# Attention and routed experts: loop products in plain fp32, scores one unit ahead, routing tables and zero rows earlier

## The diff under test

The products of queries, keys, values, up projection and gate become plain fp32 matmuls; their high and low parts, and the VectorE, ScalarE and GpSimd instructions that made these in the loop, go. The prefix sums stay fp32r. The up products move from a bank of their own to the two shared banks, and ScalarE's GELU reads them there. The bank set free becomes a third one for scores, and TensorE makes the scores of a unit two slots earlier than VectorE handles them; it waits for the ReLU that last read the same bank. The tables of the third part are made at the end of the second, and the zero rows are stored earlier: five of 21 stores at the loop's start, eight after the loop, eight among the first blocks.

```diff
 def scores_at(s):
+    return s if s < 2 else unit_at(s, -2)
+
+
+def threshold_at(s):
     return unit_at(s, 0)

+Z_BANK = tuple(u % 3 if u < 12 else u % 2 for u in range(UNITS))
+
+
+def z_before(u):
+
+    return next(v for v in range(u - 1, u - 1 - UNITS, -1) if Z_BANK[v % UNITS] == Z_BANK[u])
-SHARED = {2: [("q", 1, "h")], 3: [("mean2", 0, "f")], 4: [("k", 1, "h")], 5: [("var2", 0, "f")],
-          6: [("v", (0, 0, 1), "h")], 7: [("spread2", 0, "f")], 8: [("v", (0, 1, 1), "h")], 9: [("logits", 0, "f")],
-          10: [("q", 2, "h")], 11: [("xrow", 0, "f")], 12: [("k", 2, "h")], 13: [("mean", 0, "n")],
-          15: [("prefix", 0, "f"), ("v", (1, 0, 1), "h")], 16: [("q", 3, "h")], 17: [("var", 0, "n"), ("v", (1, 1, 1), "h")],
-          18: [("k", 3, "h")], 19: [("spread", 0, "n")],
-          22: [("v", (0, 0, 0), "n")], 24: [("v", (0, 1, 0), "n")], 26: [("q", 0, "n")],
-          28: [("k", 0, "n")], 29: [("v", (1, 0, 0), "n")], 31: [("v", (1, 1, 0), "n")], 33: [("base", 0, "f")]}
-UP_AT = {9: 0, 11: 1, 14: 2, 16: 3, 19: 4, 21: 5, 24: 6, 26: 7}
+SHARED = {2: [("q", 1, "h")], 3: [("mean2", 0, "f"), ("k", 1, "h")], 5: [("var2", 0, "f")],
+          6: [("v", (0, 0, 1), "h")], 7: [("spread2", 0, "f")], 8: [("v", (0, 1, 1), "h")],
+          9: [("up", 0, "f"), ("logits", 0, "f")], 10: [("q", 2, "h")], 11: [("xrow", 0, "f")],
+          12: [("k", 2, "h"), ("up", 1, "f")], 13: [("mean", 0, "n")], 14: [("up", 2, "f")],
+          15: [("prefix", 0, "f"), ("v", (1, 0, 1), "h")], 16: [("q", 3, "h"), ("up", 3, "f")],
+          17: [("var", 0, "n"), ("v", (1, 1, 1), "h")], 18: [("k", 3, "h"), ("up", 4, "f")], 19: [("spread", 0, "n")],
+          22: [("v", (0, 0, 0), "n"), ("up", 5, "f")], 24: [("v", (0, 1, 0), "n"), ("up", 6, "f")],
+          26: [("q", 0, "n"), ("up", 7, "f")], 28: [("k", 0, "n")], 29: [("v", (1, 0, 0), "n")],
+          31: [("v", (1, 1, 0), "n")], 33: [("base", 0, "f")]}
+UP_AT = {s: arg for s, v in SHARED.items() for what, arg, _ in v if what == "up"}
...
-        wqk_hi, wqk_lo = sbuf("wqk_hi", [P, 1024], F32R), sbuf("wqk_lo", [P, 1024], F32R)
-        wvo_hi, wvo_lo = sbuf("wvo_hi", [P, 1024], F32R), sbuf("wvo_lo", [P, 1024], F32R)
-        gate_hi, gate_lo = sbuf("gate_hi", [P, NEXP], F32R), sbuf("gate_lo", [P, NEXP], F32R)
+        wqk, wvo = sbuf("wqk", [P, 1024]), sbuf("wvo", [P, 1024])
...
-            ew_hi, ew_lo = sb("ew_hi", [P, NSH * FF], F32R), sb("ew_lo", [P, NSH * FF], F32R)
+            ew_up = sb("ew_up", [P, NSH * FF])
             ew_dn = sb("ew_dn", [P, NSH * FF])
             wst = [sb(f"wst{i}", [P, FF]) for i in range(2)]
             wpack = [sb(f"wpack{i}", [P, 2 * FF], F32R) for i in range(2)]
-            x1_hi, x1_lo = sb("x1_hi", [P, NT], F32R), sb("x1_lo", [P, NT], F32R)
-            x2f = sb("x2f", [P, NT])
-            x2_hi, x2_lo = sb("x2_hi", [P, NT], F32R), sb("x2_lo", [P, NT], F32R)
+            x1, x2f = sb("x1", [P, NT]), sb("x2f", [P, NT])
             k_full = [sb(f"k_full{r}", [P, NT]) for r in range(4)]
             q_only = [[sb(f"q_only{j}{r}", [P, NT]) for r in range(4)] for j in range(2)]
...
-            z = banks[0:2]
+            z = (banks[0], banks[1], banks[6])
             at = banks[2]
             y = banks[3]
             shb = banks[4:6]
-            up = banks[6]
...
                 if what == "logits":
-                    pe.wait_ge(x2_done, body.at(1, f=1))
+                    wait_read(pe, body, use_of(body, "spread2", 0))
                     for c in range(4):
                         cols = slice(c * IC, (c + 1) * IC)
-                        last = three(sh[0:IC, c * NEXP:(c + 1) * NEXP], x2_hi[:, cols], x2_lo[:, cols],
-                                     gate_hi[:], gate_lo[:])
+                        last = nc.tensor.matmul(sh[0:IC, c * NEXP:(c + 1) * NEXP], x2f[:, cols], gate_raw[:],
+                                                start=True, stop=True)
+                elif what == "up":
+                    if arg == 0:
+                        wait_read(pe, body, use_of(body, "spread2", 0))
+                        if body.i is None and body.nf == 0:
+                            pe.wait_ge(up_loaded, 16 * NSH)
+                    cols = slice(arg * P, (arg + 1) * P)
+                    last = nc.tensor.matmul(sh[:, 0:NT], ew_up[:, cols], x2f[:], start=True, stop=True)
...
                 elif what in "qk":
                     cols = slice((what == "k") * 512 + arg * P, (what == "k") * 512 + (arg + 1) * P)
-                    last = three(sh[:, 0:NT], wqk_hi[:, cols], wqk_lo[:, cols], x1_hi[:], x1_lo[:])
+                    last = nc.tensor.matmul(sh[:, 0:NT], wqk[:, cols], x1[:], start=True, stop=True)
...
-                    last = three(sh[0:IC, :], x1_hi[:, rows], x1_lo[:, rows], wvo_hi[:, cols], wvo_lo[:, cols])
+                    last = nc.tensor.matmul(sh[0:IC, :], x1[:, rows], wvo[:, cols], start=True, stop=True)
...
             def pe_scores(pe, body, u, count):

                 p, b, j = head_of(u)
-                wait(pe, relu_done, count(u - 1, UNITS))
+                wait(pe, relu_done, count(z_before(u) + 1, UNITS))
...
                     q0 = b * TP + c * IC
-                    last = nc.tensor.matmul(z[u % 2][0:NI[c], c * TP:(c + 1) * TP], q_only[j][p][:, q0:q0 + NI[c]],
+                    last = nc.tensor.matmul(z[Z_BANK[u]][0:NI[c], c * TP:(c + 1) * TP], q_only[j][p][:, q0:q0 + NI[c]],
                                             k_full[p][:, b * TP:(b + 1) * TP], start=True, stop=True)
                 last.then_inc(z_done, 1)
...
-            def pe_up(pe, body, d):
-
-                cols = slice(d * P, (d + 1) * P)
-                if d == 0:
-                    pe.wait_ge(x2_done, body.at(1, f=1))
-                    if body.i is None and body.nf == 0:
-                        pe.wait_ge(w_lo_done, NSH)
-                wait(pe, gelu_done, body.at(d, f=SBLOCKS))
...
-                pe.wait_ge(gelu_done, body.at(d + 1, f=SBLOCKS))
+                wait_read(pe, body, use_of(body, "up", d))
...
+                elif what == "up":
+                    act.wait_ge(sh_done, sh_at(body, k + 1))
+                    nc.scalar.activation(g_raw[arg % 2][:], sh[:, 0:NT], ACT.Gelu,
+                                         bias=up_bias[:, arg:arg + 1]).then_inc(free, 1)
...
                 elif what == "spread":
                     dve.wait_ge(sh_done, done)
-                    nc.vector.tensor_tensor(xc[:], xc[:], sh[:, 0:NT], ALU.mult)
-                    dve.drain()
-                    nc.vector.tensor_copy(x1_hi[:], xc[:])
-                    dve.drain()
-                    nc.vector.tensor_tensor(x1_lo[:], xc[:], x1_hi[:].bitcast(F32), ALU.subtract).then_inc(free, 1)
+                    nc.vector.tensor_tensor(x1[:], xc[:], sh[:, 0:NT], ALU.mult).then_inc(free, 1)
                 elif what == "spread2":
                     dve.wait_ge(sh_done, done)
                     nc.vector.tensor_tensor(x2f[:], xc[:], sh[:, 0:NT], ALU.mult).then_inc(free, 1)
-                    dve.drain()
-                    nc.vector.tensor_copy(x2_hi[:], x2f[:])
-                    dve.drain()
-                    nc.vector.tensor_tensor(x2_lo[:], x2f[:], x2_hi[:].bitcast(F32), ALU.subtract).then_inc(x2_done, 1)

             def softmax(dve, body):
...
-                    if body.h and scores_at(s) is not None:
-                        threshold(dve, scores_at(s), newton, this_group(body))
+                    if body.h and threshold_at(s) is not None:
+                        threshold(dve, threshold_at(s), newton, this_group(body))
...
+            def tables(dve):
+                nc.vector.tensor_copy(tails[:], runb[0:1, :]).then_inc(tails_made, 1)
+                nc.vector.memset(plus[:], 1.0)
+                dve.drain()
+                nc.vector.memset(plus[:, 0:NEXP + 1:NEXP], 0.0)
+                ...
+                nc.vector.tensor_copy(table_i[:], table_f[:].rearrange("p a k b -> p (a k b)"))
+                nc.vector.drain().then_inc(tabled, 1)
...
                 @block.sync
                 def _(sp):
+                    for k in range(TOP):
+                        sp.dma_start(slots_of(bins, (k * REGIONS + NEXP) * CAP), zero).then_inc(spare_zeroed, 16)
+                    for r in range(RING):
+                        sp.dma_start(slots_of(out, r * BLK), zero[:, :, 0:P]).then_inc(spare_zeroed, 16)
                     sp.dma_start(wext.rearrange("e p c -> p e c"), ext[:]).then_inc(ext_stored, 16)
...
                     either(sp, rows, lambda: (bodies(sp, lambda b, nw: sp_body(sp, b), 1, True),
                                               sp.wait_ge(base_stored, 32 * G)))
+                    sp.wait_ge(spare_zeroed, 16 * (TOP + RING))
+                    sp.wait_ge(tails_made, 1)
+                    for q in range(NEXP):
+                        tail = sp.value_load(tails[0:1, q:q + 1], min_val=0, max_val=TOP * REGIONS * CAP - BLK)
```

(93 more changed lines are left out.)

107 lines of the change are left out of this document (18 added, 89 removed).

## The program it belongs to

```python
h = tok(x, ...)                                   # [64, 221, 128]
n = layernorm(h)
q, k, v = split(n @ W_qkv)                        # 8 heads of 64
attn = sparsemax(einsum('bhid,bhjd->bhij', q, k) * SCALE)
h = h + (attn @ v) @ W_out + b_out
t = layernorm(h)
shared = sum_n gelu(t @ sw1[n].T + sb1[n]) @ sw2[n].T + sb2[n]
probs = softmax(t @ gate_w.T + gate_b)            # 8 experts
cw = probs where among the top 2, else 0
routed = sum_e cw[:, e] * (gelu(t @ rw1[e].T + rb1[e]) @ rw2[e].T + rb2[e])
h = h + shared + routed
```

## The kernel as it stood

| what | value |
|---|---|
| time, median of three | 3231.39 us (3230.75 to 3234.77) |
| profiled execution: time, span | 3241.22 us, 3239.5 us |
| TensorE (PE) busy | 2877.7 us, 89% |
| VectorE (DVE) busy | 1994.2 us, 62% |
| ScalarE (ACT) busy | 1621.9 us, 50% |
| GpSimd (POOL) busy | 879.3 us, 27% |
| VectorE, first MAX8 of a threshold (L1003) | 369.8 us idle before it, most of it (350.4 us) released by the scores (L756) |
| mean granted TensorE clock | 0.957 of full speed |

### Profiler output for the unedited kernel

One profiled execution on the slowest core, in us unless ns is written; L12 is line 12 of the kernel. 1 busy time (PEld: TensorE's weight loads), 2 busy tenths in 40 slices (PEclk: granted clock), 3 DMA queues, 4 the chain that ended last, 5 costly groups with the idle time before them and its releaser, 6 DMA issues. The chain is left out here.

```text
span 3239.5 us, 54775 instructions
## 1 busy us (share of the span) xinstructions
PE 2877.7 (89%) x14948; PEld 2367.9 (73%) x14948; DVE 1994.2 (62%) x7433; ACT 1621.9 (50%) x3238; POOL 879.3 (27%) x770
## 2 busy tenths in 40 slices
PE   7999688999999889999998898999898974999997
PEld 5888577777777777777777777777777753777775
DVE  3321677777777777777777777777777752322332
ACT  2210455555555555555555555555555542555554
POOL 0000111111221111112211111122111132887887
PEclk9999899999999999999999999999999986999999
DMA  5321400000000000000000000000000005889997
GB/s 168 127 103 63 141 20 25 16 15 16 17 20 16 16 23 16 15 16 18 20 16 19 20 15 15 16 19 18 16 21 18 13 19 170 211 210 213 214 210 150
DMA packets 145338, 200.25 MB, mean 62 GB/s; under 512 B 45808, under 2 KB 120944, under 8 KB 145136
## 3 DMA queue, kind: packets, MB, share of 16 engines
q1 hardware_dynamic: 80960, 164.06, 16.6%
q0 software_dynamic: 62592, 34.19, 7.2%
q10 hardware_dynamic: 1584, 0.15, 0.0%
HBM read 140.27 MB, written 59.94 MB: 62 GB/s over the span
## 5 line engine op out<-in xcount | busy, mean ns | idle before, releaser
L855 ACT ACTIVATE a<-bank,ntau 111x221 f32<-111x221 f32 (+1 forms) x1024 | 400.0, 443 | 621.2 <-DVE ntau L1019 613.5
L1003 DVE MAX8 cand<-bank 111x8 f32<-111x221 f32 (+1 forms) x1024 | 352.8, 386 | 369.8 <-PE bank L756 350.4
L802 PE MATMUL bank<-at_full,v_full 111*128 111x222 f32 (+1 forms) x2048 | 515.6, 375 | 70.4 <-ACT at_full L876 69.9
L756 PE MATMUL bank<-k_full,q_only 128*111 128x222 f32 (+1 forms) x2048 | 501.1, 369 | 2.7 <-ACT a L855 2.7
L802 PEld LDWEIGHTS bank<-at_full,v_full 111*128 111x128 f32 (+1 forms) x2048 | 366.7, 195 | 177.6 <-ACT at_full L876 160.7
L1496 POOL DMA_INDIRECT out_T<-yrow,ids x264 | 407.0, 1542 | 156.1 <-issue 83.8
L756 PEld LDWEIGHTS bank<-k_full,q_only 128*111 128x111 f32 (+1 forms) x2048 | 375.7, 184 | 41.2 <-issue 11.8
L1006 DVE MATCH_REPLACE8 z_rest<-cand,bank 111x221 f32<-111x221 f32 (+1 forms) x1024 | 379.8, 379 | 0.0
L876 ACT ACTIVATE at_full<-bank 111x442 f32<-111x442 f32 x512 | 275.4, 538 | 204.5 <-PE bank L788 203.4
L1101 POOL DMA_INDIRECT bins<-xrow,slot_i x256 | 353.1, 1379 | 86.9 <-issue 74.9
L1010 DVE MAX8 cand<-z_rest 111x8 f32<-111x221 f32 (+1 forms) x1024 | 349.0, 383 | 37.6
(11 more groups left out here) (199 smaller groups left out, 5184.5 us busy)
## 6 DMA issues: line engine op xcount, KB each, us to landing
wb<-wblk SPq DMA_DIRECT2D x88, 768.0 KB
raw<-in_xT SPq DMA_DIRECT2D x32, 792.0 KB, 5.5
xr<-bins SPq DMA_DIRECT2D x88, 216.0 KB, 2.7
h_scratch<-stage SPq DMA_DIRECT2D x8, 888.0 KB, 4.9
h_next<-h_scratch SPq DMA_DIRECT2D x32, 222.0 KB, 6.7
h_res<-h_scratch SPq DMA_DIRECT2D x32, 222.0 KB, 2.5
out_T<-brow SPq DMA_DIRECT2D x32, 222.0 KB
wblk<-wpack SPq DMA_DIRECT2D x9, 512.0 KB, 2.9
```

Of the source, the lines that this page charges most:

```text
L756: last = nc.tensor.matmul(z[u % 2][0:NI[c], c * TP:(c + 1) * TP], q_only[j][p][:, q0:q0 + NI[c]], k_full[p][:, b * TP:(b + 1) * TP], start ...
L802: last = nc.tensor.matmul(y[:, b * TP:(b + 1) * TP], v_full[0:n, b, jc, cols], at_full[u % 2][0:n, jc, :], start=u == 0 and jc == 0, stop= ...
L855: last = nc.scalar.activation(a[u % 2][0:NI[c], c, 0:T], z[u % 2][0:NI[c], c * TP:c * TP + T], ACT.Relu, bias=ntau[0:NI[c], u, c:c + 1])
L1003: nc.vector.max(cd[0:NI[c], c, 0:8], zu[0:NI[c], c * TP:c * TP + T])
```

## Measured

Run time went down by 3.0%.

| | before | after |
|---|---|---|
| time, median | 3231.07 us (3229.00 to 3234.77) | 3133.12 us (3130.58 to 3136.94) |
| ratio, 95% interval | 1 | 0.9697 (0.9680 to 0.9713) |
| span of the profiled execution | 3239.5 us | 3133.1 us |
| TensorE busy | 2877.7 us, 89% | 2930.2 us, 94% |
| VectorE busy | 1994.2 us, 62% | 1933.5 us, 62% |

The kernel became 3% faster, 98 us. The length of a group can be read from the mean of h_next, which TensorE makes once a group: the row of that product gives the first and last start of its 32 rounds, 31 groups apart. First the row of the kernel before, then that of the kernel after (count: shortest, median and longest in ns; then first and last start in us).

The account below looks back on a forecast made before the run. TensorE was taken to set the pace in the loop over 32 groups. 3231 + 113 (plain products) - 138 (waits) - 20 (smaller waits) - 22 (zero stores) = 3164, stated as 3165 us; range 3090 to 3270 us.

Parts of the forecast that it names:

- main reason: Loop over 32 groups: scores one unit earlier start the threshold and ReLU chain earlier, cutting TensorE's waiting.
- 4.9 us were forecast: TensorE's waits in the loop: 4.3 us a group, 138 us, expected to go, plus 20 us of smaller waits.
- 3.5 us were forecast: TensorE work added in each loop group by plain fp32 query, key, up and value products: 3.5 us.
- two waits nearly vanish: Loop: TensorE's waits for copied attention and the sum ahead of the last transposes nearly all go, 3.3 us a group.
- the wait for the squares at the group's boundary: Loop: longer matmuls and two fewer VectorE copies should fill about 1.0 us a group of this TensorE wait.
- Smaller waits: TensorE waits of the same kind as the larger ones, estimated to save 20 us more.
- the matmuls follow one another without gaps inside a group: Loop over 32 groups: TensorE sets the pace, its matmuls gapless inside a group while VectorE mostly waits for scores.
- 113 us for plain fp32: Loop: 16 products at 0.14 us and eight value products at 0.16 us more add 113 us over 32 groups.
- 22 us were forecast: Between loop and routed experts: taking SyncE's 21 zero stores off the path saves 22 us.
- The forecast's rival: Loop: up products in shared banks wait for ScalarE's eviction, eating the early scores' gain: 3322 us; chance of slower 0.23.

## Looking back

### Why the prediction was right, and where its terms missed

The prediction said 3165 us, between 3090 and 3270; the kernel took 3133.12 us, 0.9697 of before (0.9680 to 0.9713). Its direction and its main reason held. Its terms did not all: TensorE's idle time fell by 4.0 us a group where 4.9 us were forecast, and its busy time rose by 1.5 us, from 63.9 to 65.4 us, where 3.5 us were forecast. Over 32 groups these are errors of about 30 and 64 us in opposite directions, so that the sum came within 32 us is partly luck.

**The main cause.** The kernel is faster because TensorE makes the scores one unit earlier, with a third bank to put them in. With the early scores alone taken out of the kernel after, it ran at 1.0079 of before (1.0054 to 1.0105), so they are worth 3.8%, 123 us. With them left in and only the third bank taken away it ran at 1.0221 (1.0191 to 1.0250), since TensorE then waited 143 us for the ReLU that frees a bank, in 2000 us. Both belong together. By difference the other parts come out so: the tables gain 22 us, and the plain products with all that leaves VectorE lose 48 us where the scores are not early (1.0079 with the tables' 0.0069 added back is 1.0148); 123 + 22 - 48 us is the gain measured, within 1 us.

**The waits: right, somewhat too large.** The prediction had two waits nearly vanish, those for the copied attention and for the sum ahead of the last transposes, because both hang on scores, threshold and ReLU. They did: 51.4 to 5.4 us, and 40.8 us to none, in 2000 us; with the early scores taken out again they were 39.6 and 39.8 us. It also had 1.0 us a group come off the wait for the squares at the group's boundary. That step failed: the wait was 51.5 us in 28 groups and is 55.8 us in 29. Smaller waits gave 0.9 us a group where 0.6 us had been estimated. In all TensorE's listed waits fell by 3.9 us a group, where 4.9 us were forecast. That the matmuls follow one another without gaps inside a group, as the prediction began, did not fit the trace of the kernel before: the wait for the copied attention came 112 times in 28 groups, up to 0.6 us each.

**The dearer products: the work about right, the time less.** The prediction counted 113 us for plain fp32, 3.5 us a group, from the distance of matmul starts. Where both kinds of product were run with early scores and no VectorE copies, TensorE was busy 65.4 us a group with the plain ones and 62.3 us with three passes, near the forecast; but it waited 0.6 us less, so the plain products cost 2.6 us a group by the traces, 83 us over 32 groups, and 74 us by the times. Against the kernel before, TensorE's busy time rose by 1.5 us alone, as its clock rose too (below). And the prediction counted the copies that made the high and low parts only as a share of the 1.0 us at the squares' wait. With three passes and early scores, leaving them out made the kernel 0.9775 - 0.9536 = 2.4% faster, 77 us. So with early scores plain products and three passes with copies came out the same (0.9766, the kernel after with the tables' gain taken off, and 0.9775 measured).

**Why copies on a half idle engine cost time.** Once TensorE runs ahead, VectorE's thresholds are the next thing in line. Copies of the two norms, 2.0 us of VectorE a group, put back into the kernel after raised TensorE's waits for ReLU and copied attention from 12.4 to 36.7 us in 1950 us, 0.9 us a group, and the group became 0.9 us longer. With three passes, leaving the copies out cut the same waits from 47.5 to 17.1 us, 1.1 us a group, and the group became 3.1 us shorter by the traces, 2.4 us by the times; the granted clock went from 0.97 to 0.99 at the same time. What goes beyond the waits isn't shown to come from the copies: the clock did not fall when they were put back into the kernel after (0.99, against 0.98 without), and the run without them multiplied zeros in the low parts. In the kernel before VectorE waited 350 us for scores over the whole run. That the same copies lay in idle time there is argued, not shown: plain products with no copies, and the up products in the shared banks, made a group longer without early scores (72.26 against 70.61 us), but no run took out the copies alone.

**The clock: the term that was left out.** The prediction gave no term to TensorE's clock. The granted clock from 500 to 2450 us rose from 0.96 to 0.98, which in full-speed time is about 39 us of 1950 us, 1.4 us a group. With the early scores taken out again it was 0.96, and the same matmuls kept TensorE busy 67.1 us a group instead of 65.4 us. So of the 4.1 us a group that the early scores are worth with plain products, 2.4 us are idle time and about 1.7 us the same work taking longer, most of it by the clock (0.02 of 65 us is 1.3 us, an estimate). The 1.4 us a group make 45 us over 32 groups, more than the 32 us by which the sum missed. The clock did not follow the sum of the waits: with only the third bank taken away it was 0.98, although TensorE waited 6.7 us a group, as much as before (6.6 us). It was not varied by itself, and what raised it stays open.

**The tables: the number right, the reason half right.** 22 us were forecast because all 21 zero stores would leave the path between loop and routed blocks. With this part alone the kernel before ran at 0.9931 (0.9907 to 0.9956), 22 us. But eight stores stayed on the path, 10.9 us of the 22 us in the kernel after. What made up for them was mostly the making of the tables, 8.3 us on the path before, which the prediction did not count. That the two came out nearly equal is luck.

**The slower side.** The forecast's rival was that up products in the shared banks would bring new waits for ScalarE and eat the gain. No such wait is among those listed for the kernel after, whose only new one is 7.3 us in 2000 us, for a score bank. The 3322 us named for it also lay above the forecast's own range, which ended at 3270 us.

### What to carry to other kernels

Price a change of several parts by what each does to the engine that waits next: running one engine ahead paid here only with the buffer that lets it, and work on the next engine then counted as time (0.9 us a group of 2.0 us of copies). Before giving an instruction on a half idle engine no price, ask whether its idle time consists of waits that the same change removes. When a step is dear on one engine and cheap on another (plain products here, 2.6 us a group, against copies, 0.9 to 3.1 us), try it with and without the other changes, as its sign can turn: plain products with no copies (and the up products in the shared banks) lost 1.65 us a group without early scores, and with early scores in both, plain products were 0.5 us a group ahead of three passes with copies by the traces and level with them by the times.

### What the runs showed of the hardware that was not expected

The same wait did not always lower the clock. TensorE waited 1.93 us for the squares in each of two neighbouring groups of the kernel after (timeline of TensorE; start, us, operation, idle before):

```profile
1389.66 0.91 PE L691 MATMUL bank<-mean_w,sq 128*111 128x1 f32 x8 [1.93 <-ACT sq L889]
1390.44 1.00 PE L811 MATMUL bank<-at_full,v_full 111*128 111x222 f32 x4
...
1457.41 1.46 PE L691 MATMUL bank<-mean_w,sq 128*111 128x1 f32 x8 [1.93 <-ACT sq L889]
1458.73 1.83 PE L811 MATMUL bank<-at_full,v_full 111*128 111x222 f32 x4
```

After the first the next two plain products (x4) took 1.00 us, after the second 1.83 us, and the granted clock of the stretches around them was 1.00 (1385 to 1395 us) and 0.72 (1453 to 1465 us). So the same wait was followed by lost time beyond its own length in one group and not in the other, and a sum of waits alone misses that. Over the whole loop, too, the clock did not follow the sum: with two score banks TensorE waited 6.7 us a group at a granted clock of 0.98, in the kernel before 6.6 us at 0.96. The Trainium skill (TensorE: Matmul & The Clock Gate, section Part 1: The HAM clock gate) says that the clock gate has two states, half and full; the near doubling from 1.00 to 1.83 us agrees with it.

In the kernel with three passes and no copies the low parts of the activations were all zero, and a pass over them took as long as the passes behind it, 0.20 us from start to start.

```profile
1443.36 0.37 PE L676 MATMUL bank<-x_lo,wqk_hi 128*128 128x444 f32 x1
1443.56 0.36 PE L677 MATMUL bank<-x_hi,wqk_lo 128*128 128x444 f32 x1
1443.76 0.36 PE L675 MATMUL bank<-x_hi,ew_hi 128*128 128x444 f32 x1
```
